# Loading x by partition quadrants from three queues, and starting the adjacency gathers without a wait for x

### What does this kernel compute?

```python
# x: (8192, 128) float32, adj: (8192, 8192) int32
a = adj.astype(x.dtype)
x1 = a @ x / jnp.sum(a, axis=1, keepdims=True)
x = _layernorm(x + jnp.concatenate([x1, x], axis=1) @ weight + bias)

h = jnp.einsum('ni,oi->no', x, W)
e = (h @ a1)[:, None] + (h @ a2)[None, :]
e = jnp.where(adj == 0, -jnp.inf, e)
x = _layernorm(x + jax.nn.softmax(e, axis=1) @ h)
```

### What does the change do?

X in quadrants, gathers behind GpSimd's own part of x, stores in quadrants.

A transfer of x now covers one quadrant of 32 partitions, with the partition as the outermost dimension. SP loads the quadrants 0 and 1; ScalarE loads the first quarter of the quadrants 2 and 3, GpSimd their other three quarters. The first group (four tiles' words of each quadrant) comes by transfers of its own. GpSimd no longer waits for x ahead of the gathers; they stand behind its six x transfers. The stores of the output are split by quadrants in the same way, and the last tile's rows leave from SP and ScalarE.

```diff
-    x_groups = x.rearrange("(a g w c) f -> g a w (c f)", a=NQ, w=QUAD, c=BYTES)
-    out_groups = out.rearrange("(a g w c) f -> g a w (c f)", a=NQ, w=QUAD, c=BYTES)
+    x_quarters = x.rearrange("(a s b w c) f -> s a w b (c f)", a=NQ, s=QUARTERS, b=NB // QUARTERS, w=QUAD, c=BYTES)
+    out_groups = out.rearrange("(a g w c) f -> g a w c f", a=NQ, w=QUAD, c=BYTES)
...
+        def load_first_words(eng, a):
+            eng.dma_start(x_all[QUAD * a:QUAD * (a + 1), 0:BYTES, :].rearrange("p c f -> p (c f)"),
+                          x_quarters[0, a][:, 0, :]).then_inc(s_xfirst, 16)
+
+        def load_x(eng, s, a, landed):
+            first = 1 if s == 0 else 0
+            eng.dma_start(x_all[QUAD * a:QUAD * (a + 1), QBLK * s + BYTES * first:QBLK * (s + 1), :]
+                          .rearrange("p (b c) f -> p b (c f)", c=BYTES), x_quarters[s, a][:, first:, :])\
+                .then_inc(landed, 16)
+
+        def store_last_rows(eng, a):
+            j = GROUPS - 1
+            eng.dma_start(out_groups[loads[j], a, :, GROUP - 1, :],
+                          y_out[QUAD * a:QUAD * (a + 1), j % 4, GROUP - 1, :]).then_inc(s_outl, 16)
...
         def _(sp):
-            for j in range(GROUPS):
-                sp.dma_start(x_all[:, GROUP * j:GROUP * (j + 1), :].rearrange("p c f -> p (c f)"), x_groups[j])\
-                    .then_inc(s_x[j], 16)
+            for a in (0, 1):
+                load_first_words(sp, a)
+            for s in range(QUARTERS):
+                for a in (0, 1):
+                    load_x(sp, s, a, s_x[s])
...
             def store_rows(j):
                 sp.wait_ge(s_out, last_turn(j) + 1)
-                sp.dma_start(out_groups[loads[j]], y_out[:, j % 4, :, :].rearrange("p c f -> p (c f)"))\
-                    .then_inc(s_outst[j % 4], 16)
+                for a in range(NQ):
+                    sp.dma_start(out_groups[loads[j], a], y_out[QUAD * a:QUAD * (a + 1), j % 4, :, :])\
+                        .then_inc(s_outst[j % 4], 16)
...
             sp.wait_ge(s_out, TILES - 1)
-            sp.dma_start(out_groups[loads[j], :, :, 0:(GROUP - 1) * F],
-                         y_out[:, j % 4, 0:GROUP - 1, :].rearrange("p c f -> p (c f)")).then_inc(s_outl, 16)
+            for a in range(NQ):
+                sp.dma_start(out_groups[loads[j], a, :, 0:GROUP - 1, :],
+                             y_out[QUAD * a:QUAD * (a + 1), j % 4, 0:GROUP - 1, :]).then_inc(s_outl, 16)
             sp.wait_ge(s_out, TILES)
-            sp.dma_start(out_groups[loads[j], :, :, (GROUP - 1) * F:GROUP * F], y_out[:, j % 4, GROUP - 1, :])\
-                .then_inc(s_outl, 16)
+            store_last_rows(sp, 0)
+            store_last_rows(sp, 1)
...
         def _(act):
+            for a in (2, 3):
+                load_first_words(act, a)
             act.dma_start(w0_sb[:, :, :], w0.rearrange("(c p) f -> p c f", p=P)).then_inc(s_const, 16)
+            for a in (2, 3):
+                load_x(act, 0, a, s_x[0])
...
+            act.wait_ge(s_out, TILES)
+            store_last_rows(act, 2)
+            store_last_rows(act, 3)
...
             def transpose_x(j):
-                pe.wait_ge(s_x[j], 16)
+                if j == 0:
+                    pe.wait_ge(s_xfirst, 16 * NQ)
+                elif j < QUARTERS:
+                    pe.wait_ge(s_x[0], 16 * NQ)
+                else:
+                    pe.wait_ge(s_x[j // QUARTERS], 16 * 2)
+                    pe.wait_ge(s_xp[j // QUARTERS], 16 * 2)
...
                                pattern=[[-1, P]], channel_multiplier=1).then_inc(s_fill, 1)
+            for s in range(1, QUARTERS):
+                for a in (2, 3):
+                    load_x(pool, s, a, s_xp[s])
             for a in range(NQ):
...
-            pool.wait_ge(s_x[GROUPS * 3 // 4 - 1], 16)
```

More of the change, by code:

```diff
@@ L199, in bass_two_graph_layers @@
         g_banks = [ps_agg[1], ps_small]
-        s_x = [sem(f"x_landed{j}") for j in range(GROUPS)]
+        s_xfirst = sem("x_first_words_landed")
+        s_x = [sem(f"x_landed{s}") for s in range(QUARTERS)]
+        s_xp = [sem(f"x_lower_landed{s}") for s in range(QUARTERS)]
         s_const = sem("w0_landed")
@@ L365, in weighted_at @@
             return exponents_at(g) + 1
-        ALL_STORED = [16 * sum(1 for j in range(GROUPS - 1) if j % 4 == s) for s in range(4)]
+        ALL_STORED = [16 * NQ * sum(1 for j in range(GROUPS - 1) if j % 4 == s) for s in range(4)]
+        def load_first_words(eng, a):
[10 more added lines that the diff above has]
+                          y_out[QUAD * a:QUAD * (a + 1), j % 4, GROUP - 1, :]).then_inc(s_outl, 16)
         @block.sync
         def _(sp):
-            for j in range(GROUPS):
-                sp.dma_start(x_all[:, GROUP * j:GROUP * (j + 1), :].rearrange("p c f -> p (c f)"), x_groups[j])\
-                    .then_inc(s_x[j], 16)
+            for a in (0, 1):
[3 more added lines that the diff above has]
+                    load_x(sp, s, a, s_x[s])
             sp.dma_start(w1_sb[:, :], w1).then_inc(s_const1, 16)
@@ L427, in _ @@
             sp.wait_ge(s_out, TILES - 1)
-            sp.dma_start(out_groups[loads[j], :, :, 0:(GROUP - 1) * F],
-                         y_out[:, j % 4, 0:GROUP - 1, :].rearrange("p c f -> p (c f)")).then_inc(s_outl, 16)
+            for a in range(NQ):
+                sp.dma_start(out_groups[loads[j], a, :, 0:GROUP - 1, :],
+                             y_out[QUAD * a:QUAD * (a + 1), j % 4, 0:GROUP - 1, :]).then_inc(s_outl, 16)
             sp.wait_ge(s_out, TILES)
-            sp.dma_start(out_groups[loads[j], :, :, (GROUP - 1) * F:GROUP * F], y_out[:, j % 4, GROUP - 1, :])\
-                .then_inc(s_outl, 16)
+            store_last_rows(sp, 0)
+            store_last_rows(sp, 1)
             for s in range(4):
                 sp.wait_ge(s_outst[s], ALL_STORED[s])
-            sp.wait_ge(s_outl, 16 * 2)
+            sp.wait_ge(s_outl, 16 * 2 * NQ)
             sp.wait_ge(s_flag, 1)
@@ L1063, in rows_out @@
                 if c == 0:
-                    wait(dve, s_outst[j % 4], 16 * (j // 4))
+                    wait(dve, s_outst[j % 4], 16 * NQ * (j // 4))
                 dve.tensor_scalar(y_out[:, j % 4, c, :], z[:, u % 2, :], mean_var[:, u % 2, 0:1],
```

### Where does the old version spend its time?

The page is one execution under the profiler, slowest core; times in us unless marked ns, Lnnn a source line. Parts: engine busy times, 40 slices in busy tenths (PEclk is TensorE's granted clock), DMA queues, the critical chain, the costliest instruction groups (busy, mean ns, idle before and its releaser), DMA issues.

```text
span 1084.8 us, 21982 instructions
## 1 busy us (share of the span) xinstructions
PE 1009.0 (93%) x8783; PEld 879.1 (81%) x8783; DVE 678.0 (63%) x1599; ACT 612.4 (56%) x630; POOL 277.3 (26%) x269
## 2 busy tenths in 40 slices
PE   6359898898899999999999999999999999999996
PEld 6348777787787888888888888888888888888885
DVE  2237767777767677778666766555553755656654
ACT  2349779888878888888777676757421110000000
POOL 0215444334343344444332323222000000000000
PEclk9869999998999999999999999999999999999998
DMA  2779999999999999999999999999330022222011
GB/s 92 235 247 419 423 421 420 423 421 421 422 420 422 421 417 416 414 421 421 405 397 354 371 340 362 321 332 320 120 125 2 11 84 84 84 82 67 29 42 32
DMA packets 50382, 305.36 MB, mean 281 GB/s; under 512 B 5348, under 2 KB 6628, under 8 KB 16740
## 3 DMA queue, kind: packets, MB, share of 16 engines
q0 software_dynamic: 36864, 268.45, 62.5%
q1 hardware_dynamic: 12996, 35.25, 9.1%
q10 hardware_dynamic: 416, 0.20, 0.1%
HBM read 286.29 MB, written 17.59 MB: 280 GB/s over the span
## 4 chain that ended last, share of the span: by engine, by line
PE 61%; DMA 27%; ACT 5%; SPq 3%; issue 2%; DVE 1%; POOL 0%; ACTq 0%; DVEq 0%
PE ps_agg L342 34%; DMA adj_in<-in_adj_dram,chunk 24%; PE ps_part L342 22%; ACT edges L489 4%; PE ps_y L342 4%; DMA x_all<-in_x_dram 3%; SPq L373 3%; PE ps_h L666 1%; PE ps_x1T L659 0%; POOL adj_in L1227 0%; DVE packed L844 0%; DVE edgesT L831 0%; PE ps_y L604 0%; PE ps_h L604 0%; ACT L505 0%
## 5 line engine op out<-in xcount | busy, mean ns | idle before, releaser
L342 PE MATMUL ps_agg<-parts,edgesT 128*128 128x257 f16 (+1 forms) x5312 | 620.5, 276 | 29.3 <-DVE edgesT L831 29.3
L342 PEld LDWEIGHTS ps_agg<-parts,edgesT 128*128 128x128 fp8e4 x5312 | 523.8, 99 | 113.0 <-DVE edgesT L831 33.1
L489 ACT ACTIVATE edges<-adj_in 128x2048 fp8e4<-128x2048 int32 x256 | 480.8, 1904 | 74.0 <-DMA adj_in<-in_adj_dram,chunk 70.4
L1227 POOL DMA_INDIRECT adj_in<-in_adj_dram,chunk x256 | 275.8, 1077 | 481.0 <-ACT edges L489 435.6
L831 DVE STREAM_TRANSPOSE edgesT<-edges 128x512 uint32<-128x512 uint32 x256 | 168.3, 691 | 74.1 <-ACT edges L489 73.3
L342 PE MATMUL ps_part<-parts,edgesT 128*128 128x258 f16 x1664 | 194.6, 273 | 0.0
L342 PEld LDWEIGHTS ps_part<-parts,edgesT 128*128 128x128 fp8e4 x1664 | 162.6, 98 | 22.8
L559 ACT ACTIVATE std<-mean_var,eps 128x1 f32<-128x1 f32 x64 | 18.9, 295 | 204.2 <-DVE mean_var L1052 204.2
L844 DVE SCALAR_TENSOR_TENSOR packed<-edgesT,packed 128x2048 uint32<-128x2048 uint32 x48 | 109.8, 2288 | 0.1
L342 PE MATMUL ps_part<-parts,packed 128*128 128x258 f16 x836 | 96.4, 273 | 0.0
L342 PEld LDWEIGHTS ps_part<-parts,packed 128*128 128x128 fp8e4 x836 | 81.7, 98 | 11.8
(11 more groups left out here) (117 smaller groups left out, 594.2 us busy)
## 6 DMA issues: line engine op xcount, KB each, us to landing
x_all<-in_x_dram SPq DMA_DIRECT2D x16, 256.0 KB
adj_in<-in_adj_dram,chunk POOLq DMA_INDIRECT x256
out_dram<-edges SPq DMA_DIRECT2D x15, 256.0 KB
partial_sums<-partial SPq DMA_DIRECT2D x13, 258.0 KB
adj_in<-partial_sums SPq DMA_DIRECT2D x13, 258.0 KB, 5.9
packed_adj<-packed SPq DMA_DIRECT2D x3, 1024.0 KB
adj_in<-packed_adj SPq DMA_DIRECT2D x2, 1024.0 KB, 6.6
packed<-packed_adj SPq DMA_DIRECT2D x1, 1024.0 KB, 5.5
```

Of the source, the lines that this page charges most:

```text
L342: done = eng.matmul(bank[:, 0:cols], rows[:, n // BYTES, n % BYTES, :], moving[:, n, :], start=(n == first), stop=(n == last))
L489: act.activation(edges[:, r // 2, r % 2, :], adj_in[:, m % SLOTS, :], ACT.Copy, scale=EDGE[t % GROUP], saturate=False).then_inc(s_conv, 1)
L1227: pool.indirect_dma_start(adj_in[:, m % SLOTS, :], None, adj_chunks, bass.IndirectOffsetOnAxis(chunk[:, 0:1], 0), element_offset=first_row ...
```

### What were the times without the change?

| what | value |
|---|---|
| time, median of 3 runs | 1086.97 us (1086.44 to 1087.42) |
| profiled execution: its own time, its span | 1086.57 us, 1084.8 us |
| TensorE busy (share of the span) | 1009.0 us (93%) |
| ScalarE, VectorE, GpSimd busy | 612.4, 678.0, 277.3 us |
| mean granted TensorE clock | 0.972 |
| the chain that ended last, by engine | PE 61%, DMA 27%, ACT 5%, SP's queue 3% |

### Did it help?

Run time went down by 3.0%.

The changed kernel takes 1054.78 us (1054.24 to 1055.17), against 1086.97 us before: a ratio of 0.9703, with a 95% interval of 0.9690 to 0.9717. The span of the profiled execution is 1052.6 us, 32.2 us shorter.

The account below looks back on a forecast made before the run. The prediction took the start to be bound by x's load on four DMA engines, then by TensorE's dense stage. 1086.97 us less 35 (earlier first contraction) and 1.5 (stores) gave 1050.5, predicted as 1050 us, range 1039 to 1061.

Parts of the forecast that it names:

- The main cause: At the start: x is carried by four of sixteen DMA engines; 32 partitions outermost put it on all sixteen.
- The early gathers: At the start: gathers that start earlier; given no saving of their own, named only as a risk of starving x.
- The load of x: At the start: 4 MB of x at 420 GB/s take 10 us; the dense stage starts at about 7 us.
- lump for waits and conversions: Before the first contraction: some 8 us for waits between engines, the warming transposes and the first conversions.
- The forecast's 40 us: First contraction: expected to start near 40 us instead of 75.3, which is 35 us less.
- 24 us for x with six gathers: At the start: x together with the first six gathers takes 24 us on all sixteen engines.
- The dense stage: Before the first contraction: limited by TensorE at full clock, 1.55 us a group, 25 us for 16 groups.
- The shift to the end: Behind the first contraction: the whole stream and its contractions move forward by the same 35 us.
- The stores: At the end, 5.8 us after VectorE's last piece: spread stores save 1.5 us.
- The other side: At the start: earlier gathers starve x, landing near 67 us, TensorE at half clock, longer store list: 1090 us; slower 0.03.

### Why was the prediction right, and which of its terms were mis-sized?

The prediction was 1050 us (1039 to 1061), by a first contraction 35 us earlier and stores 1.5 us shorter; the kernel took 1054.78 us, with 31.6 us and 0.5 us.

**The main cause: right.** It held that x was loaded by four of sixteen DMA engines, one for each step of the transfer's outermost dimension, and that 32 partitions outermost would put all of them to work. Three layouts of x, all issued by SP, show it: two steps gave a DMA share of 0.13 and 51 GB/s, four steps (the kernel before) 0.27 and 104 GB/s, 32 steps 1.07 and 222 GB/s, and two, four and 16 to 18 packets of x were under way at a time. With two steps the kernel took 1129.05 us, and with the quadrant layout of x alone, from SP alone and with GpSimd's wait kept, 1055.16 us, as good as the whole change.

The Trainium skill states this rule in "DMA: Bandwidth & Descriptors" (section "Why a DMA increments its semaphore by 16 and not by 1"): the number of engines is the largest number up to 16 that divides the slowest dimension of both access patterns. By that rule, these three layouts have 2, 4 and 16 engines, and the shares of this case's traces agree (0.13, 0.27, 1.07).

**The early gathers: not the gain.** The prediction gave them no saving of their own. Without the wait for x, but with the old layout, the kernel took 1090.75 us, 0.35% longer than before; with the wait put back into the changed kernel it took 1058.34 us, 3.6 us longer than without. So the early gathers cost with the old layout and gain a little with x from three queues; with x by quadrants from SP alone, 1055.16 us were reached without them. They have room to come late because ScalarE converts the first quarter of the adjacency only at 31 us, while dense work on x goes on.

**The load of x: mis-sized.** "4 MB at 420 GB/s take 10 us", and with it the start of the dense stage at 7 us, is the step that failed. With all engines busy, x moved at 222 GB/s when one quadrant after the other came from one queue, and at 246 GB/s between 6 and 12 us in the changed kernel, before any gather moved. There the rest of the first quarter landed 9.29 us after its issue, and the dense stage, after its first group, went on at 12.1 us instead of 7 us. The lower rate is only part of this. With x from SP alone, in the order of use, the first quarter landed at 8.9 us; with three queues the later quarters shared the engines with it, and 2.29 MB of x had moved when its 1.05 MB were there (1.31 MB with SP alone). From there the sum was good: 15 groups at 1.55 us are 23.3 us, and 8.3 us more (the forecast said 8) lead to 43.68 us. That this lump for waits and conversions came so close is luck in part, since it was not worked out from rows. The forecast's 40 us lacks the 5.1 us of the later start, less one group that was already done. Its 24 us for x with six gathers should have been 25 us at its own rate, but did not enter the sum.

The Trainium skill's "SBUF — State Buffer" (section "Door 1: The DMA port swizzle") says that a transfer's rate goes by how many of 16 SBUF ports its partitions reach, and that the partitions 0 to 63 reach no more of them than 0 to 31 do. An estimate from its port formula is 8 of 16 ports for one quadrant, half of its 436 GB/s, 218 GB/s; the 222 GB/s measured with one quadrant after the other agree.

**The dense stage: right in size, nearly right in cause.** The prediction took it as TensorE's work, 1.55 us a group. In the chain of the changed kernel a pair of groups takes 3.17 us, 1.585 us a group. TensorE is nearly full (1.76 to 1.96 of each 2 us between 22 and 30 us): it waits 0.24 us in each pair, for a copy on VectorE. The chain goes through that wait: product on TensorE 1.17 us, split on ScalarE 0.61, split and copy on VectorE up to the next product.

**The shift to the end: right.** The first contraction came 31.58 us earlier, the end of the stretch that waits for gathers 31.70 us, the last TensorE work 31.70 us. In all six kernels that ran, the last VectorE piece ends 1003.6 to 1004.4 us after the start of the first contraction, for first contractions between 43.0 and 117.4 us.

| what was changed against the kernel before | first contraction, us | last VectorE piece ends, us | time, us |
|---|---|---|---|
| nothing | 75.26 | 1078.97 | 1086.97 |
| the whole change | 43.68 | 1047.27 | 1054.78 |
| the whole change, but with the wait for x | 46.88 | 1051.32 | 1058.34 |
| no wait for x, alone | 79.86 | 1084.14 | 1090.75 |
| x by quadrants from SP, alone | 42.98 | 1046.97 | 1055.16 |
| x in pairs of quadrants, alone | 117.35 | 1121.60 | 1129.05 |

**The stores: mis-sized.** 1.5 us were forecast for stores spread over more engines; from VectorE's last piece to the end it went from 5.83 to 5.33 us, and 5.58 us in the changed kernel with the wait put back; 5.76 to 5.83 us are the values of the four kernels with the old stores. So 0.2 to 0.5 us came of it, and no run had the new stores alone. In the changed kernel SP's first issue for the last rows took 1.51 us, so its second started 1.5 us after VectorE's last piece.

**The other side did not come.** The prediction's strongest counter-case was that early gathers starve x. They do with x on four engines, where without the wait the last of x landed at 72.1 us instead of 67.5. With the three queues of the changed kernel x's first quarter landed at 12.1 us with early gathers and at 12.0 us without them: the gathers stand behind GpSimd's part of x, and their first packet starts at 16.2 us. They do delay the end of x, whose last packet ends at 26.6 us instead of 19.4, but nothing in the chain waits for that.

**What stays open.** In both kernels whose gathers begin near 19 us (the changed kernel with the wait for x put back, and x by quadrants from SP with the old wait), one pair of groups between 23 and 30 us takes 5.2 us instead of 3.17. That is why the layout alone, ahead by 2.76 us up to then, ends with 0.7 us, and it is 2.0 of the 3.2 us that the restored wait cost. The rest lies ahead of it, in a longer stretch at 1.2 GHz: the granted clock is 0.50 from 14 to 16 us and 0.71 from 16 to 18 us, against 0.64 and 1.00 without the wait. In both kernels ScalarE began a split about 2 us or more after TensorE had made its operand (at 25.9 us for one made by 23.1, at 26.5 us for one made by 24.6), while GpSimd was issuing the last of its first six gathers. What held ScalarE there was not tried.

### What carries over to other kernels?

Where a load holds up the start, read the DMA share beside the rate: 0.27 at 104 GB/s, with a queue whose issues block for 2.4 us each, was here a transfer that ran on four engines, and its outermost dimension was the place to look. Change the layout first, alone and on one queue; more queues and earlier gathers added nothing measurable to it here (1054.78 us against 1055.16). Issue first what is used first: with three queues the first quarter of x landed 3.2 us later than from one queue in the order of use. In this kernel the start ends in a long, steady stream and handed its saving to the end whole (31.58 us at the first contraction, 31.70 at the last), so price the start by the moment at which the stream gets going, and price the load by a rate measured with the same partitions, not by that of other transfers.

### What did the runs show of the hardware that was not expected?

A full DMA share is no full rate. Pieces of x into one quadrant of 32 partitions at a time moved at 222 GB/s with all engines busy (1.07), where gathers into 128 partitions moved at 420 GB/s (1.01), and where x into four quadrants at once had moved at 104 GB/s with 0.27, which is 385 GB/s for a share of 1.0. The pieces of 2 KB were the same, but each took 84 ns (median) with the four engines and 158 ns with one quadrant at a time. x into two halves of the partitions at once, by SP and GpSimd, reached 304 GB/s at a share of 1.04 (12 to 16 us, in the changed kernel with the wait for x put back), and 237 GB/s at 1.08 over the next 2 us, where GpSimd's last packet ended at 16.4 us. That is more than one quadrant at a time, but not double; why it is not more was not tried.
